# Layer 1 of a two-layer sparse attention kernel: finishing a quad between the merge and the larger branch

**Trace summary.** The page is one execution under the profiler, slowest core; times in us unless marked ns, Lnnn a source line. Parts: engine busy times, 40 slices in busy tenths (PEclk is TensorE's granted clock), DMA queues, the critical chain, the costliest instruction groups (busy, mean ns, idle before and its releaser), DMA issues.

```text
span 845.5 us, 11676 instructions
## 1 busy us (share of the span) xinstructions
PE 322.5 (38%) x1866; PEld 279.1 (33%) x1867; DVE 499.5 (59%) x1427; ACT 315.7 (37%) x850; POOL 441.0 (52%) x475
## 2 busy tenths in 40 slices
PE   0034053252443524435244254344053444435422
PEld 0033043252333414425244244333053443334422
DVE  4565627858667686785866862332036556556564
ACT  0011033233342433423334235222066566466563
POOL 3007356766657575576665844500465544545543
PEclk9997565665656656566565665665567555565565
DMA  9999999999989999999999522200322222222265
GB/s 264 216 222 220 227 233 212 220 216 227 220 193 226 210 221 221 215 218 217 232 219 210 125 57 62 68 15 23 89 66 49 71 65 62 61 64 67 63 59 57
DMA packets 47356, 126.41 MB, mean 150 GB/s; under 512 B 8088, under 2 KB 32840, under 8 KB 40012
## 3 DMA queue, kind: packets, MB, share of 16 engines
q0 software_dynamic: 19328, 99.46, 56.9%
q1 hardware_dynamic: 19362, 19.68, 8.1%
q10 hardware_dynamic: 8618, 6.76, 2.7%
HBM read 190.03 MB, written 9.96 MB: 237 GB/s over the span
## 4 chain that ended last, share of the span: by engine, by line
DVE 22%; issue 20%; POOL 17%; DMA 13%; PE 9%; DVEq 9%; ACT 6%; ACTq 3%; POOLq 1%; SPq 0%
POOL st_mask L387 6%; POOL st_rows L378 6%; DVE scan_buf L890 6%; DMA scan_buf<-in_adjT 4%; DMA st_rows<-in_feat,idx_f 4%; POOL st_rows L422 4%; DMA st_mask<-in_adjT,idx_m 3%; PE ps_S L775 3%; DVE tmax L959 2%; ACT scan_buf L520 2%; PE ps_T L742 2%; DMA st_rows<-table,idx_h 2%; DVEq L891 2%; DVE y L1033 2%; DVE stats L1038 1%
## 5 line engine op out<-in xcount | busy, mean ns | idle before, releaser
L387 POOL DMA_INDIRECT st_mask<-in_adjT,idx_m x112 | 166.2, 1484 | 41.3 <-issue 29.9
L890 DVE TENSOR_TENSOR scan_buf<-scan_buf 128x5488 bf16<-128x5488 bf16 (+2 forms) x84 | 153.3, 1825 | 26.0 <-DMA scan_buf<-in_adjT 21.5
L422 POOL DMA_INDIRECT st_rows<-table,idx_h x128 | 121.6, 950 | 49.2 <-issue 36.2
L378 POOL DMA_INDIRECT st_rows<-in_feat,idx_f x112 | 110.2, 984 | 41.6 <-issue 29.9
L959 DVE TENSOR_REDUCE tmax<-ps_S 110x4 f32<-110x1024 f32 x28 | 34.3, 1225 | 147.5 <-PE ps_S L776 104.9
L342 POOL DMA_DIRECT2D scan_buf<-in_adjT x56 | 31.5, 584 | 109.6 <-issue 55.8
L574 ACT ACTIVATE xn<-y,shifts,rstd 110x128 f32<-110x128 f32 x112 | 46.3, 490 | 106.9 <-DVE shifts L1059 106.9
L754 PE MATMUL ps_O<-V,probT 128*110 x480 | 77.9, 329 | 21.4 <-ACT probT L529 21.2
L754 PEld LDWEIGHTS ps_O<-V,probT 128*110 128x110 f32 x480 | 71.7, 220 | 26.4 <-issue 26.4
L845 PE MATMUL ps_S<-ident,scan_buf 128*110 128x128 f32 x120 | 29.3, 426 | 115.8 <-ACT scan_buf L652 115.8
L742 PE MATMUL ps_T<-ident,prob 110*128 110x110 f32 x240 | 51.0, 393 | 42.8 <-ACT prob L505 41.2
(11 more groups left out here) (144 smaller groups left out, 783.7 us busy)
## 6 DMA issues: line engine op xcount, KB each, us to landing
scan_buf<-in_adjT POOLq DMA_DIRECT2D x56, 1347.5 KB, 17.3
masks<-fill ACTq DMA_DIRECT2D x16, 220.0 KB, 11.3
fill<-masks SPq DMA_DIRECT2D x16, 220.0 KB, 2.5
x_all<-in_feat SPq DMA_DIRECT2D x1, 3136.0 KB, 15.0
table<-hrow SPq DMA_DIRECT2D x14, 223.4 KB
xT_sb<-in_xT SPq DMA_DIRECT2D x14, 220.0 KB, 7.3
xres<-in_x SPq DMA_DIRECT2D x14, 220.0 KB
x_all<-xn SPq DMA_DIRECT2D x14, 220.0 KB
```

Of the source, the lines that this page charges most:

```text
L378: pool.indirect_dma_start(out=st_rows[:, 0, u, 0:D], out_offset=None, in_=feat, in_offset=bass.IndirectOffsetOnAxis(idx_f[:, u:u + 1].bitc ...
L387: pool.indirect_dma_start(out=st_mask[:, u, :], out_offset=None, in_=adjT, in_offset=bass.IndirectOffsetOnAxis(idx_m[:, u:u + 1].bitcast(U ...
L422: pool.indirect_dma_start(out=st_rows[:, 1 - h, u, :], out_offset=None, in_=table, in_offset=bass.IndirectOffsetOnAxis(idx_h[:, h, u:u + 1 ...
L890: nc.vector.tensor_tensor(units[:, :, 0:keep], units[:, :, 0:keep], units[:, :, w - keep:w], ALU.max)
```

**Timings so far.**

| what | value |
|---|---|
| median of 3 runs | 852.93 us (849.34 to 853.04) |
| profiled execution, its own time | 847.31 us |
| span of the profile | 845.5 us |
| VectorE busy | 499.5 us (59%) |
| GpSimd busy | 441.0 us (52%) |
| TensorE matmul busy | 322.5 us (38%) |
| ScalarE busy | 315.7 us (37%) |

**Reference program.**

```python
# x: 6144 x 128, adj: 6144 x 6144 (0 or 1, sparse)
x = _layernorm(x + _L0_gnn_ref(x, L0_gnn_input, adj, L0_gnn_weight))
x = _layernorm(x + _L1_gnn_ref(x, adj, L1_gnn_W, L1_gnn_a))

def _L1_gnn_ref(input, adj, W, a):
    h = input @ W
    s1 = h @ a[:F_, 0]
    s2 = h @ a[F_:, 0]
    e = leaky_relu(s1[:, None] + s2[None, :], negative_slope=0.01)
    masked = where(adj > 0, e, -9e15)
    return softmax(masked, axis=1) @ h
```

**Modification.** In layer 1 the body of `attended` (now `ended`) moves into the loop over turns. It stands behind the merge and ahead of `larger_branch`, from quad 1 on, and works on whichever sums that turn merged into. VectorE signals the result (s_att[1] and s_rstd[1], once each) at the end of a quad's turns, behind the larger branch. ScalarE waits for these when it sets the sums of the next quad and when it normalizes, and it now normalizes and stores quad q-1 behind quad q's turn, where it was quad q-2. The signal that the maxima are ready is sent one drain and one copy earlier. Layer 0 keeps its place and order.

```diff
@@ -446,10 +446,12 @@
                 nc.scalar.mul(mean0[:, 0:D], ps_X[:, 0:D], 1.0 / real_rows).then_inc(s_meanc, 1)
 
             def sums_from_mean(layer, q, odd):
-                if at_least(q, 2):
-                    act.wait_ge(s_att[layer], moved(act, q, -1))
+                if layer == 1 and at_least(q, 1):
+                    act.wait_ge(s_att[1], q)
+                elif at_least(q, 2):
+                    act.wait_ge(s_att[0], moved(act, q, -1))
                 elif q == 1:
-                    act.wait_ge(s_mg[layer], 2)
+                    act.wait_ge(s_mg[0], 2)
                 mean = mean0 if layer == 0 else mean1
                 nc.scalar.copy(acc[0:G, odd, :, :], mean[0:G, :].unsqueeze(1).to_broadcast([G, Q, D + 1])
                                ).then_inc(s_init[layer], 1)
@@ -565,7 +567,7 @@
                 weights_turned(0, t)
 
             def rows_normalized(layer, r, odd):
-                act.wait_ge(s_rstd[layer], r + 1)
+                act.wait_ge(s_rstd[layer], r + 1 if layer == 0 else moved(act, r, 2))
                 if layer == 0 and at_least(r, 2):
                     act.wait_ge(s_st, (r - 1) * 32)
                 if layer == 1 and at_least(r, 2):
@@ -672,16 +674,14 @@
                     turn1(t)
                 if below(q, NQ - 1):
                     sums_from_mean(1, moved(act, q, 1), 1 - odd)
-                if at_least(q, 2):
-                    rows_normalized(1, moved(act, q, -2), odd)
-                    store_output(moved(act, q, -2), odd)
+                if at_least(q, 1):
+                    rows_normalized(1, moved(act, q, -1), 1 - odd)
+                    store_output(moved(act, q, -1), 1 - odd)
 
             act.wait_ge(s_st, 32 * NQ)
             differences(1)
             in_quads(act, quad1)
             weights_turned(1, end)
-            rows_normalized(1, NQ - 2, (NQ - 2) % 2)
-            store_output(NQ - 2, (NQ - 2) % 2)
             rows_normalized(1, NQ - 1, (NQ - 1) % 2)
             store_output(NQ - 1, (NQ - 1) % 2)
             for odd in range(2):
@@ -983,9 +983,9 @@
                 nc.vector.tensor_tensor(part(at, 0), mold[0:G, :], mnew[0:G, :], ALU.subtract)
                 nc.vector.tensor_tensor(part(at, 1), s1, mnew[0:G, :], ALU.subtract)
                 nc.vector.scalar_tensor_tensor(out=part(at, 2), in0=s1, scalar=SLOPE, in1=mnew[0:G, :],
-                                               op0=ALU.mult, op1=ALU.subtract)
-                dve.drain()
-                nc.vector.tensor_copy(mold[0:G, :], mnew[0:G, :]).then_inc(s_max[1], 1)
+                                               op0=ALU.mult, op1=ALU.subtract).then_inc(s_max[1], 1)
+                dve.drain()
+                nc.vector.tensor_copy(mold[0:G, :], mnew[0:G, :])
 
             def larger_branch(t):
                 dve.wait_ge(s_branch, t + 1)
@@ -1017,25 +1017,39 @@
                     else:
                         maxima1(t, q)
                     later = within(dve, ((t - lo) + 31) // 32, 0, 1)
-                    merge(layer, t, later if odd else within(dve, 1 - later, 0, 1))
+                    at_acc = later if odd else within(dve, 1 - later, 0, 1)
+                    merge(layer, t, at_acc)
                     if layer == 1:
+                        if at_least(q, 1):
+                            dve.wait_ge(s_xn[1], moved(dve, q, -1))
+                            apart(dve)
+                        row = later if isinstance(q, int) and q == 0 else within(dve, later + moved(dve, q, -1), 0, NQ - 1)
+                        ended(1, row, bass.ds(at_acc, 1))
                         larger_branch(t)
-
-            def attended(layer, q, odd):
-                dve.drain()
-                nc.vector.reciprocal(rden[0:G, :], acc[0:G, odd, :, D:D + 1].rearrange("i g o -> i (g o)"))
-                dve.drain()
+                if layer == 1:
+                    dve.drain()
+                    dve.sem_inc(s_att[1], 1)
+                    dve.sem_inc(s_rstd[1], 1)
+
+            def ended(layer, q, odd):
+                def mine(tile, g):
+                    return tile[0:G, odd, g, 0:D].rearrange("i o d -> i (o d)")
+
+                def factors(tile):
+                    return tile[0:G, odd, :].rearrange("i o g -> i (o g)")
+
+                dve.drain()
+                nc.vector.reciprocal(rden[0:G, :], acc[0:G, odd, :, D:D + 1].rearrange("i s g o -> i (s g o)"))
+                dve.drain()
+                for g in range(Q):
+                    source = mine(xres, g) if layer == 0 else x1_all[0:G, bass.ds(q, 1), g, :].rearrange("i o d -> i (o d)")
+                    last = nc.vector.scalar_tensor_tensor(out=mine(y, g), in0=mine(acc, g),
+                                                          scalar=rden[0:G, g:g + 1], in1=source, op0=ALU.mult, op1=ALU.add)
                 if layer == 0:
-                    dve.wait_ge(s_xrl[odd], halved(dve, q) * 16 + 16)
+                    last.then_inc(s_att[0], 1)
+                dve.drain()
                 for g in range(Q):
-                    source = xres[0:G, odd, g, :] if layer == 0 else \
-                        x1_all[0:G, bass.ds(q, 1), g, :].rearrange("i o d -> i (o d)")
-                    last = nc.vector.scalar_tensor_tensor(out=y[0:G, odd, g, :], in0=acc[0:G, odd, g, 0:D],
-                                                          scalar=rden[0:G, g:g + 1], in1=source, op0=ALU.mult, op1=ALU.add)
-                last.then_inc(s_att[layer], 1)
-                dve.drain()
-                for g in range(Q):
-                    nc.vector.bn_stats(stats[0:G, g, :], y[0:G, odd, g, :])
+                    nc.vector.bn_stats(stats[0:G, g, :], mine(y, g))
                 dve.drain()
                 for g in range(Q):
                     nc.vector.bn_aggr(mv[0:G, g, :], stats[0:G, g, :])
@@ -1054,11 +1068,19 @@
                     nc.vector.scalar_tensor_tensor(out=root[0:G, :], in0=root[0:G, :], scalar=scale, in1=other[0:G, :],
                                                    op0=ALU.mult, op1=ALU.add)
                     dve.drain()
-                nc.vector.reciprocal(rstd[0:G, odd, :], root[0:G, :])
-                dve.drain()
-                nc.vector.scalar_tensor_tensor(out=shifts[0:G, odd, :], in0=mv[0:G, :, 0:1].rearrange("i s o -> i (s o)"),
-                                               scalar=-1.0, in1=rstd[0:G, odd, :], op0=ALU.mult, op1=ALU.mult
-                                               ).then_inc(s_rstd[layer], 1)
+                nc.vector.reciprocal(factors(rstd), root[0:G, :])
+                dve.drain()
+                last = nc.vector.scalar_tensor_tensor(out=factors(shifts), in0=mv[0:G, :, 0:1].rearrange("i s o -> i (s o)"),
+                                                      scalar=-1.0, in1=factors(rstd), op0=ALU.mult, op1=ALU.mult)
+                if layer == 0:
+                    last.then_inc(s_rstd[0], 1)
+
+            def attended(layer, q, odd):
+                if layer == 0:
+                    dve.drain()
+                    dve.wait_ge(s_xrl[odd], halved(dve, q) * 16 + 16)
+                    apart(dve)
+                ended(layer, q, bass.ds(odd, 1))
 
             def quad0(q, odd):
                 quad_turns(0, q, odd)
@@ -1100,9 +1125,8 @@
 
             def quad1(q, odd):
                 quad_turns(1, q, odd)
-                if at_least(q, 1):
-                    attended(1, moved(dve, q, -1), 1 - odd)
-
+
+            nc.vector.memset(alpha[:, 0, :], 1.0)
             dve.wait_ge(s_st, 32 * NQ)
             in_quads(dve, quad1)
             finish(1, end)
```

More of the change, by code:

```diff
@@ L1019, in quad_turns @@
                     later = within(dve, ((t - lo) + 31) // 32, 0, 1)
-                    merge(layer, t, later if odd else within(dve, 1 - later, 0, 1))
+                    at_acc = later if odd else within(dve, 1 - later, 0, 1)
+                    merge(layer, t, at_acc)
                     if layer == 1:
-                        larger_branch(t)
-            def attended(layer, q, odd):
-                dve.drain()
-                nc.vector.reciprocal(rden[0:G, :], acc[0:G, odd, :, D:D + 1].rearrange("i g o -> i (g o)"))
-                dve.drain()
-                if layer == 0:
-                    dve.wait_ge(s_xrl[odd], halved(dve, q) * 16 + 16)
-                for g in range(Q):
-                    source = xres[0:G, odd, g, :] if layer == 0 else \
-                        x1_all[0:G, bass.ds(q, 1), g, :].rearrange("i o d -> i (o d)")
-                    last = nc.vector.scalar_tensor_tensor(out=y[0:G, odd, g, :], in0=acc[0:G, odd, g, 0:D],
-                                                          scalar=rden[0:G, g:g + 1], in1=source, op0=ALU.mult, op1=ALU.add)
-                last.then_inc(s_att[layer], 1)
+                        if at_least(q, 1):
[3 more added lines that the diff above has]
+                        ended(1, row, bass.ds(at_acc, 1))
+                        larger_branch(t)
```

**Effect.** The kernel now needs 5.1% more time.

The change makes the kernel slower: 895.06 us median (893.63 to 895.86, 4 runs) against 852.16 us (849.34 to 853.04, 4 runs), a ratio of 1.0508 with a 95% interval of 1.0478 to 1.0537. The profiled execution took 894.75 us, with a span of 893.1 us.

A forecast was written before the change was run, and what follows sets the result against it. A ring over VectorE and ScalarE was to bound layer 1: 18.29 us plus about 0.5 for drains and signals, 18.8 against 15.62 us a turn. Over 13 turns that adds 41 us, giving 894 us, range 880 to 907.

The forecast's parts named there:

- The ring of waits: Layer 1 turn: the late signal chains VectorE's work with ScalarE's steps between quads, 18.8 us a turn against 15.62.
- The first term: Layer 1 turn, from the probT copy to the merge: 4.96 us, first piece of the 18.29 us sum.
- What VectorE gains: Layer 1, VectorE alone: the end of the quad partly fills its 1.46 us wait ahead of prob, saving about 1.4 us a turn.
- The number of turns that pay: Layer 1's 14 turns: the first has no end of a quad, so 13 pay 3.2 us each, 41 us.
- The other side: ScalarE's steps between quads already waiting: VectorE's chain bounds the turn, 1.4 us shorter over 13 turns, 835 us; faster 0.04.

**Why the prediction was right.**

The prediction forecast 894 us, with a range of 880 to 907 us. The changed kernel took 895.06 us, the kernel before 852.16 us.

**The main cause.** Setting the next quad's sums and normalizing on ScalarE wait for a signal that VectorE gives only behind the end of the quad and the larger branch of the same turn. ScalarE works in its program's order, so everything behind that wait (the setting, xn, the store, the start of the next quad's loop, the probT copy) moves behind VectorE's work, where it ran beside it before. One turn grows from 15.62 to 19.03 us. With the end of the quad left in its new place, the signals given where the results are made and ScalarE back at normalizing quad q-2, the kernel took 845.95 us against 850.7 us of the kernel before on the same chip; the changed kernel is at 1.0508 times its own kernel before. So the net loss is in the signals and in ScalarE's order, and not in the place of the end of the quad. Only in the first turn does the new place still cost something: there it works on sums that nobody reads, and with both edits that turn took 13.51 us, where it took 11.75 us in the kernel before.

**The ring of waits.** The prediction said that the late signal closes a ring, a chain of steps over two engines that comes back to its start and so sets the time of a turn, and it summed the ring to 18.8 us. The trace after has 19.03 us: 4.95 us from the probT copy to the merge (709.80 to 714.75, forecast 4.96), 7.48 us for the merge and the end of the quad (714.75 to 722.23, forecast 6.90), 1.28 us up to the start of the next sums (722.23 to 723.51, forecast 1.23 for the larger branch) and 5.32 us from there to the next probT copy (723.51 to 728.83, forecast 5.20). The forecast had 0.5 us more for signals and drains, an estimate that no run shows as a term of its own: the next sums start 0.07 us behind the larger branch. The time it stood for lies for the most part within the end of the quad: from the reciprocal to the shifts it takes 6.17 us (716.06 to 722.23), where it took 5.68 us (714.53 to 720.21), with gaps ahead of y and rstd in the new form. Perfetto Trace Analysis in the Trainium skill, section Sequencer-only Instruction (DRAIN, etc), says of instructions such as a drain that the profiler shows neither their semaphore wait nor the time their signal takes to arrive; the trace agrees in so far as ScalarE's 6.61 us ahead of the sums are a gap, released by the drain, and no busy row.

**The first term was right by luck in part.** The 4.96 us from the probT copy to the merge were read from one turn of the kernel before, in which TensorE's sixteen matmuls ran at the lower clock and took 3.65 us. In the next turn they took 2.44 us, and the merge started 3.96 us behind the copy (721.28 to 725.24). Over eleven inner turns the mean was 4.55 us before and is 5.00 us after. With the mean of before the sum would have been 0.4 us a turn, about 5 us in all, lower. That the longer turn also brings the lower clock in nearly every turn was not part of the forecast.

```profile
725.24 1.13 DVE L1001 SCALAR_TENSOR_TENSOR acc<-acc,alpha,ps_O 110x129 f32 x4 [0.28 <-issue]
```

**What VectorE gains.** The prediction put a gain of 1.4 us a turn on VectorE alone, off the ring, since the end of the quad would fill the wait ahead of prob. That wait is gone in the changed kernel, but VectorE waits 5.26 us ahead of the merge instead, and nothing came of it. Part of the gain came out once ScalarE was no longer held: with early signals and quad q-2 normalized, an inner turn took 14.7 us on average against 15.5, which is 0.8 us and not 1.4.

**The second wait.** The prediction named the wait ahead of the next sums. It did not name that normalizing quad q-1 needs the shifts of the same turn, which is a wait of its own: with the signals early alone the kernel took 873.11 us, because xn still waits 4.02 us for this turn's shifts. In the changed kernel this second wait is hidden behind the first, so the sum was not wrong by it.

**The number of turns that pay.** This step missed: it said that the first turn has no end of a quad, and that the 13 others pay 3.2 us each. The changed kernel runs the end of a quad in quad 0 as well, and not from quad 1 on; y is computed 60 times in layer 1 where it was 56 times, and the first turn grew from 11.75 to 14.54 us. The last turn, behind which no sums are set, went from 16.74 to 16.13 us. So 13 turns do pay, but not those that were named, 3.36 us each on average (43.7 us, less 0.6 us in the last); that the count is the same is luck. The forecast was 41 us more and 42.9 us were measured.

**The other side.** 835 us had been given for the case that ScalarE's steps between quads turned out to be waits that were there already, and not steps that follow the new signal. In the trace after they follow it: from the start of the sums' setting to the probT copy 5.32 us, with the transposes done 3.55 us before it. With both edits together, which take ScalarE off the ring, 845.95 us was reached and not 835, since the next ring is as long as 14.61 us in the turn shown: from the probT copy to the merge 4.94 us (724.38 to 729.32), from there until prob is done 8.52 us (to 737.84, end of the quad included), and to the next probT copy, which waits for the transposes, 1.15 us (to 738.99).

**What the runs excluded.** Three other causes could have made 43 us. That the larger branch comes late: with it ahead of the end of the quad the kernel took 894.69 us, no better. That ScalarE normalizes one quad sooner: with that alone undone it took 890.82 us, as the late signal still held the setting of the sums. That the end of the quad is more expensive in its new form: VectorE has 5.8 us more busy time, and the variant that keeps this form is faster than the kernel before. The two parts of the cause cover each other: the 4 us from going two quads back alone and the 22 us from early signals alone add up to 26 us, and together they give 49 us, since either wait is enough to hold the ring.

**What to carry to other kernels.**

Moving work on one engine into its idle time paid here only once the signals that others wait for kept their place in time: give each signal behind the instruction that makes the result, and not at the end of the loop. Before a wait of an in-order engine is made later, add up what stands behind that wait on the same engine, up to the next handoff; if the sum closes a ring with the engine that signals, the ring can be the new time of a turn. Read each term of such a sum from several turns, since one turn can be off by 1 us. A consumer that lags one step more (here quad q-2 in place of q-1) cost nothing here, where the buffers allow it, and it is part of what keeps the two engines side by side; when two waits guard the same path, undo them together.

**What the runs showed of the hardware.**

TensorE's clock was lower in the longer turn. In two neighbouring turns of the changed kernel the weighted sums follow 4.14 and 4.28 us in which TensorE waited for the probT copy, and both run at the lower level. The windows of the changed kernel (window, its length, busy us and instructions of PE, PEld, DVE, ACT and POOL, granted clock, DMA share, GB/s):

```profile
710.52:714.30 3.78, 3.77 (x16) 3.45 (x16) 0.00 (x0) 3.78 (x11) 0.00 (x0) 0.50 0.01 2
729.55:733.30 3.75, 3.74 (x16) 3.45 (x16) 0.00 (x0) 3.75 (x11) 0.00 (x0) 0.50 0.25 60
612.00:873.00 261.00, 100.98 (x456) 86.93 (x456) 129.21 (x543) 129.20 (x349) 126.08 (x134) 0.55 0.27 53
```

The counterparts in the kernel before:

```profile
706.38:710.03 3.65, 3.65 (x16) 3.45 (x16) 2.34 (x8) 0.43 (x2) 2.33 (x3) 0.53 0.22 49
722.00:724.44 2.44, 2.44 (x16) 2.11 (x16) 1.86 (x6) 0.24 (x1) 1.83 (x3) 0.79 0.29 55
612.00:827.00 215.00, 93.97 (x448) 81.23 (x448) 123.63 (x516) 128.54 (x344) 111.87 (x129) 0.61 0.30 62
```

The layer 1 window of the kernel with early signals and quad q-2 normalized:

```profile
612.00:827.00 215.00, 97.72 (x450) 84.44 (x451) 130.00 (x544) 130.13 (x347) 124.13 (x135) 0.60 0.32 64
```

Between the store of one quad and the probT copy of the next, ScalarE loses more than the busy rows show. From the issue of the store at 725.93 to the probT copy at 728.83 pass 2.9 us, 0.56 us of it the issue; in the other 2.3 us it waits for nothing that the profile shows. In all that is nearly as long as its eight exponentials (3.02 us). Neither the store nor the start of a quad costs this alone. The same trace, behind quad 0, where nothing is normalized or stored, and ahead of the last probT copy, which no start of a quad precedes:

```profile
634.58 0.62 ACT L456 COPY acc<-mean 110x516 f32<-110x516 f32 x1 [4.64 <-DVEq L1030]
635.88 1.03 ACT L531 COPY probT<-ps_T 128x440 f32<-128x440 f32 x2 [0.67 <-PE ps_T L742]
...
876.22 0.54 ACTq L668 DMA_DIRECT2D out_x<-xn  x1
876.86 0.95 ACT L531 COPY probT<-ps_T 128x440 f32<-128x440 f32 x2 [0.74 <-PE ps_T L742]
```

The first of these copies starts 0.7 us behind the setting of the sums, the second 0.1 us behind the issue of the store, and both wait for the transposes only. The 2.3 us come where a quad's start stands behind a store. The kernel has the loads of the loop's bounds there, whose instructions the profile does not count as busy; that they are the 2.3 us is not shown.
